# Block maxima of h laid out in rows of four with a gap, in a feed-forward and state-space kernel on eight cores

## The edit

The block maxima of h are stored as 11 rows of 4 with one unused element after each row, instead of 44 in a row. The scaling reads them so and writes 44 in a row. The reciprocal is written to a tile of its own instead of over the maxima. The duration that the plan assumes for the scaling goes from 100 to 165 ns, and the orders are planned anew with it.

```diff
-        h_step("DVE", 100, "scale", h("largest"), ("POOL", "h_step", i - 2, "rescale"))
+        h_step("DVE", 165, "scale", h("largest"), ("POOL", "h_step", i - 2, "rescale"))
...
-        h_scale, h_abs = sb("h_scale", [P, 2, HB]), sb("h_abs", [P, HB])
+        HG = 4
+
+        h_scale, h_inv, h_abs = sb("h_scale", [P, 2, HB]), sb("h_inv", [P, HB]), sb("h_abs", [P, HB // HG, HG + 1])
...
-        def grid_ops(src, dst, mag, absmax, scale, inv, n):
+        def grid_ops(src, dst, mag, absmax, scale, inv, n, grouped=None):
+            by_block = blocks(src) if grouped is None else blocks(src).rearrange("p (g n) b -> p g n b", n=grouped)
             return dict(
-                largest=lambda: V.tensor_reduce(absmax, blocks(src), AX.X, ALU.max, apply_absolute_value=True),
+                largest=lambda: V.tensor_reduce(absmax, by_block, AX.X, ALU.max, apply_absolute_value=True),
                 scale=lambda: V.tensor_scalar(scale, absmax, SIXTH_UP, TINY, ALU.mult, ALU.max),
                 inverse=lambda: V.reciprocal(inv, scale),
                 divide=lambda: V.tensor_tensor(blocks(dst), blocks(src), spread(inv, P, n), ALU.mult),
...
-                    ops = grid_ops(hm, hq, hm, h_abs[:, :], h_scale[:, i % 2, :], h_abs[:, :], HB)
+                    ops = grid_ops(hm, hq, hm, h_abs[:, :, 0:HG], h_scale[:, i % 2, :], h_inv[:, :], HB, grouped=HG)
```

## The program it belongs to

```python
def fp4_quant_dequant(x):          # blocks of 16 along the last dim
    xb = x.reshape(shape[:-1] + (shape[-1] // BLOCK, BLOCK))
    scale = jnp.max(jnp.abs(xb), axis=-1, keepdims=True) / 6.0
    scale = jnp.maximum(scale, jnp.float32(1e-12))
    xn = xb / scale
    idx = jnp.searchsorted(_MID, jnp.abs(xn))
    q = _GRID[idx] * jnp.sign(xn) * scale
    return q.reshape(shape)
...
def _L0_ffn_ref(x, w_gate, w_up, w_down):      # widths: D = 256, FF = 704
    gate = fp4_linear(x, w_gate)
    y = fp4_linear(x, w_up)
    h = jax.nn.silu(gate) * y
    return fp4_linear(h, w_down)
...
x = x + 0.5 * _L0_ffn_ref(_layernorm(x), ...)
x = x + _L0_attn_ref(_layernorm(x), ...)       # the state-space layer: convolution, scan over 1024 steps, gate
x = x + 0.5 * _L0_ffn_ref(_layernorm(x), ...)
```

## The kernel as it stood

| | before |
|---|---|
| times of three executions, us | 858.94, 880.67, 878.55 (median 878.55) |
| profiled execution, span, us | 855.7 (slowest of 8 cores, 853.3 to 855.7) |
| TensorE matmul busy | 748.7 us, 87% of the span |
| VectorE busy | 751.4 us, 88% |
| ScalarE busy | 571.8 us, 67% |
| GpSimd busy | 490.6 us, 57% |
| chain that ended last, by engine | PE 44%, DVE 19%, ACT 16%, issue 13%, POOL 1% |

### Its profile

One profiled execution on the slowest core, in us unless ns is written; L12 is line 12 of the kernel. 1 busy time (PEld: TensorE's weight loads), 2 busy tenths in 40 slices (PEclk: granted clock), 3 DMA queues, 4 the chain that ended last, 5 costly groups with the idle time before them and its releaser, 6 DMA issues.

```text
span 855.7 us, 10482 instructions; the slowest of 8 cores (853.3 to 855.7 us)
## 1 busy us (share of the span) xinstructions
PE 748.7 (87%) x3156; PEld 451.8 (53%) x3156; DVE 751.4 (88%) x1059; ACT 571.8 (67%) x1146; POOL 490.6 (57%) x357
## 2 busy tenths in 40 slices
PE   0579997888898989999798789988999998999997
PEld 0346545544445656555464447544555655656665
DVE  6688897989998799899889997899799899999883
ACT  3844667897778557978857666968767676663431
POOL 1624513687764966845579664645787677551321
PEclk9999998999999999999899899999999999999999
DMA  8100010111120020111110111011012111100000
GB/s 247 35 0 1 1 26 14 38 37 25 38 39 13 13 37 14 26 25 38 26 25 13 44 31 26 19 32 26 13 46 41 35 28 31 31 7 7 7 20 25
DMA packets 20392, 25.70 MB, mean 30 GB/s; under 512 B 5536, under 2 KB 11552, under 8 KB 20336
## 3 DMA queue, kind: packets, MB, share of 16 engines
q1 hardware_dynamic: 20336, 25.02, 12.8%
HBM read 22.79 MB, written 2.23 MB: 29 GB/s over the span
## 4 chain that ended last, share of the span: by engine, by line
PE 44%; DVE 19%; ACT 16%; issue 13%; POOL 1%; DVEq 0%; ACTq 0%; POOLq 0%
DVE state L1484 9%; PE ps L1352 9%; PE ps L1326 9%; PE ps L1274 8%; PE ps L1263 7%; ACT kept L1113 3%; ACT ps L1090 3%; PE ps L1301 2%; PE ps L1247 2%; DVE y L1506 2%; PE ps L1231 2%; PE ps L1280 1%; PE ps L1223 1%; PE ps L1335 1%; DVE conv L1431 1%
## 5 line engine op out<-in xcount | busy, mean ns | idle before, releaser
L894 POOL TENSOR_TENSOR state<-du,b_sb 128x1024 f32<-128x1024 f32 x128 | 307.2, 2421 | 134.3 <-PE ps L1263 125.7
L1484 DVE TENSOR_TENSOR_SCAN state<-ps,state 128x512 f32<-128x512 f32 x256 | 301.2, 1208 | 11.3 <-ACT ps L1090 10.7
L1090 ACT ACTIVATE ps<-delta,a_neg 128x511 f32<-128x511 f32 x256 | 175.4, 691 | 65.4 <-DVE state L1484 63.9
L1263 PE MATMUL ps<-ident,state 128*128 128x128 f32 x1024 | 163.1, 282 | 45.9 <-ACT kept L1113 30.1
L1263 PEld LDWEIGHTS ps<-ident,state 128*128 128x128 f32 x1024 | 118.7, 142 | 154.0 <-ACT kept L1113 74.9
L1274 PE MATMUL ps<-kept,ident 128*128 128x512 f32 x384 | 199.2, 602 | 0.0
L1326 PE MATMUL ps<-wgu,xqT 128*128 128x352 f32 x512 | 173.5, 470 | 8.4 <-ACT xqT L1128 3.0
L1113 ACT ACTIVATE kept<-ps,csb 128x512 f32<-128x512 f32 x192 | 131.2, 683 | 54.6 <-PE ps L1263 53.8
L1326 PEld LDWEIGHTS ps<-wgu,xqT 128*128 128x128 f32 x512 | 93.3, 193 | 68.9 <-issue 31.9
L1352 PE MATMUL ps<-wd,hqT 128*128 128x256 f32 (+1 forms) x384 | 102.3, 403 | 4.9 <-ACT hqT L1167 4.9
L927 POOL TENSOR_TENSOR hq<-hq,h_scale 128x704 f32<-128x704 f32 x32 | 48.0, 1499 | 97.1 <-DVE hq L647 97.1
(11 more groups left out here) (149 smaller groups left out, 1027.3 us busy)
## 6 DMA issues: line engine op xcount, KB each, us to landing
b_sb<-b_rows SPq DMA_DIRECT2D x64, 256.0 KB, 4.2
tokens<-in_L_attn_x SPq DMA_DIRECT2D x4, 512.0 KB, 10.7
out<-tokens SPq DMA_DIRECT2D x16, 128.0 KB, 1.7
win<-in_L_attn_w_in SPq DMA_DIRECT2D x1, 1024.0 KB, 10.9
y<-in_L_ffn_w_down SPq DMA_DIRECT2D x1, 704.0 KB, 10.4
delta<-in_L_ffn_w_gate SPq DMA_DIRECT2D x1, 512.0 KB, 5.7
du<-in_L_ffn_w_up SPq DMA_DIRECT2D x1, 512.0 KB, 10.2
wout<-in_L_attn_w_out SPq DMA_DIRECT2D x1, 512.0 KB, 9.2
```

The costliest lines, as they stand in the source:

```text
L894: ins = G.tensor_tensor(state[:, m % NST, of, :], du[:, u % 2, of, :], b_sb[:, m % NB, :].unsqueeze(1).to_broadcast([P, ND // 2, UT]), ALU ...
L1090: A.activation(decay[:, c % NDEC, 1:], delta[:, u % 2, d, 1:], ACT.Exp, scale=a_neg[:, d, n:n + 1])\
L1263: last = T.transpose(bank_of("turn_h", m, k)[:, d * P:(d + 1) * P], state[:, m % NST, d, k * P:(k + 1) * P], ident[:, :])
L1484: V.tensor_tensor_scan(state[:, m % NST, d, :], decay[:, c % NDEC, :], state[:, m % NST, d, :], 0.0, ALU.mult, ALU.add).then_inc(S["scan_d ...
```

## Expected

It took VectorE and TensorE as both nearly full (88% and 87%), the chain of waits passing between them. It summed 858.94 us plus 0.3 minus 1, plus or minus 8, yet predicted 862 us, range 849 to 882.

## Timing with the edit

Change in run time: +0.79%.

| | before | changed |
|---|---|---|
| median of five executions, us | 858.94 | 865.59 |
| ratio of the executions compared, 95% interval | 1 | 1.0079 (1.0057 to 1.0101) |
| span of the profiled execution, us | 855.7 | 865.7 |
| the same kernels once more, in a later run, ratio | 1 | 1.0090 (1.0054 to 1.0125) |

The kernel became about 0.8% slower, well inside 2% but clear of the noise.

What follows compares the result with a forecast made beforehand.

Steps and rivals of the forecast that it cites:

- The new plan: Orders on all engines, replanned for one changed duration: expected plus or minus 8 us, centred near nothing; called the larger term.
- the sum: Whole kernel: 858.94 us, plus 0.3 longer scaling, minus 1 shorter waits, plus or minus 8; predicted 862 us.
- the two times near 880 us: Whole kernel: two of three times before stood near 880 us, cited beside the sum.
- The strongest way to the other side: Middle stages: new order makes TensorE wait for h, 2.5% worse, 881 us against 859; slower outcome given 0.10.
- The gapped read costs 30 to 65 ns each: VectorE's 32 scalings of h: reading 11 rows of 4 with a gap adds 1.0 to 2.1 us in all.
- The maxima and the reciprocal stay: VectorE's feed-forward tiles: maxima (876 ns) and reciprocal (422 ns) taken as unchanged, with the same number of elements.
- the reciprocal's own tile frees nothing earlier: VectorE's feed-forward tiles: no instruction is freed earlier, as the next tile's maxima still wait for the division.
- What the long scalings wait for cannot be said: Scaling on VectorE, 4.9 us above 32 x 0.18: cause unknown, as GpSimd worked beside an undelayed one at 243 us.
- If the gapped read waits less: Scaling on VectorE: another way to memory could free up to 3 to 4 us there, 1 to 2 at the end.

## Review

### Why the prediction missed, and where

**The main cause of the outcome is the new order of the steps, not the layout.** With the old layout kept and only the assumed duration changed from 100 to 165 ns, which replans every engine, the kernel took 1.0163 (1.0141 to 1.0185) of the time before. With the new layout kept and the old order restored it took 1.0003 (0.9987 to 1.0019). The two together are the change: 1.0079. Averaged over executions, the order costs 13.7 us on the slowest core with the old layout (870.3 against 856.6 us), and in that order the new layout gives about half of it back. With the new layout in both orders it costs 7.1 to 8.1 us (863.5 and 864.5 in two measurements against 856.4). Why this order is the slower one stays open; the runs show only its marks, told below.

Point by point:

- *The new plan would be worth plus or minus 8 us, centred near nothing.* This is the step that failed. The term was rightly named as the largest, but no row stood behind its centre, and the sum took it at nothing. It came to plus 13.7 us with the old layout, outside the 8, and to plus 7.1 to 8.1 us with the new one, at its edge. Four orders were timed with the new layout, and they lie between 0.9934 and 1.0079 of before, 5.5 us below to 7.1 us above the old order on the slowest core. So a width of 8 us held there and was too narrow with the old layout; the centre is what the sum had wrong.
- *The sum gives 862 us, in a range of 849 to 882.* The terms as stated (858.94, plus 0.3, minus 1) add up to 858.2 us. The 862 stands 3.8 us above that by no term, with only the two times near 880 us beside it. That the range held the measured 865.59 us owes something to luck: its upper side was wide because of those two times, and the layout happened to offset part of the order's cost.
- *The strongest way to the other side: the new order makes TensorE wait for h in the middle stages, 881 us.* The order did turn out slower and TensorE did idle longer, but hardly for h, and the cost was smaller: 13.7 us by the order alone and 6.7 us by the whole change, against 22. Averaged over the eight cores of the profiled executions, between 430 and 476 us VectorE idles 2.2 us in the kernel before and 6.9 in the changed one, and between 637 and 780 us TensorE idles 7.6 and 13.5 us. TensorE's largest waits in that second stretch, on the slowest core (us in total, times, longest us), first before, then changed:

```profile
PE ps L1263 <- DVE y L1506: 3.3, 6, 1.4
PE ps L1263 <- ACT kept L1113: 3.1, 6, 0.8
```

```profile
PE ps L1265 <- ACT kept L1115: 6.5, 8, 1.3
PE ps L1265 <- DVE y L1508: 6.1, 7, 3.0
```

  Both are steps of the state-space layer. For the steps of h (hm and hqT) TensorE waits, averaged over the cores, at most 0.3 us there in either kernel, and over the whole span 14.9 us before and 17.3 changed. The waits of GpSimd for the state transposes grew from 125.7 to 153.9 us. They are a mark of the order (153.2 with the order alone, 125.8 with the layout alone); whether any of these waits passes the cost on was not tested.
- *The gapped read costs 30 to 65 ns each, 1.0 to 2.1 us in all.* It cost 12 ns (180 to 192 ns median), 0.4 us in all. The plan's figures were taken for a measurement; the plan's 100 ns had never been the duration (154 ns was the shortest of the 32). The sum itself put only 0.3 us on it.
- *The maxima and the reciprocal stay, and the reciprocal's own tile frees nothing earlier.* Right: 876 and 879 ns, 422 and 420 ns. With the own tile kept, 22 rows of 2 in place of 11 rows of 4, and the old order, the average core took 854.6 us against 854.4 in the kernel before.
- *What the long scalings wait for cannot be said, since GpSimd was at work beside a short one at 243 us.* A misread row. The timeline merges neighbouring instructions of a line into one row, and GpSimd's row of two products from 237.41 us was read as if it reached the next one. In a narrower window its last product and the one after it read:

```profile
239.72 2.35 POOL L894 TENSOR_TENSOR state<-du,b_sb 128x1024 f32<-128x1024 f32 x1
244.85 2.66 POOL L894 TENSOR_TENSOR state<-du,b_sb 128x1024 f32<-128x1024 f32 x1 [2.78 <-PE ps L1263]
```

  GpSimd was idle from 242.07 to 244.85 us, and the scaling at 243.13 us took 0.18 us. It was evidence for the cause and was taken as evidence against it. All five scalings over 300 ns in the kernel before end within 0.05 us behind the end of a GpSimd instruction that was running when they began, on every core. With that seen, the gain in the scaling would have been the whole excess of 4.9 us over 32 of 0.18 us; measured, its total fell by 4.6 us.
- *If the gapped read waits less, that frees 3 to 4 us of VectorE and 1 to 2 us of the end.* It does wait less. With the layout alone VectorE's busy time fell by 6.3 us (751.4 to 745.1) and the average core gained 2.6 us (854.3 to 851.6), both more than forecast. The slowest of eight, which is the metric, gained nothing that can be measured (856.6 to 856.4). The prediction had no term for this. The cores spread further apart (8.5 us within an execution against 4.9): those at a granted clock of 0.990 or above took 847 to 851 us, those at 0.982 or below 854 to 859. In the new order the layout is worth more: 4.4 us on the average core (866.0 to 861.6), 5.8 to 6.8 us on the slowest (870.3 to 864.5 and 863.5 in two measurements). In the profiled execution with the layout alone three cores kept a granted clock of 1.00 from 120 to 160 us and ended at 847.5 to 847.9 us; the slowest had 0.87 there and ended at 856.9 us. Why the slowest core does not share the gain in the old order stays open beyond that.

What freed the scaling is how its rows are cut, not the gap. Read as 11 rows of 4 and written as 44, it never waits: longest 199 ns. Read as 22 rows of 2 with a gap and written as 44, it waits up to 2218 ns, as with 44 and 44 (2191 ns). The Trainium skill, "VectorE: DVE Perf Modes", section "Mode 2×_2P — use both read ports for one tensor", says that a VectorE instruction with one tensor source in SBUF works on both halves of it at once through two read ports, if the outermost dimension is even on both sides, or odd and equal. By that rule 44 and 44, and 22 and 44, take both ports, and 11 and 44 does not; the three measurements agree. No run here tried another odd count, or 11 rows on both sides. The Trainium skill, "SBUF — State Buffer", section "Who interferes with whom", says that this mode's second port pair is shared with GpSimd, that whichever engine issues first holds it for a whole instruction, and that the other waits. The long scalings, each ending within 0.05 us behind a GpSimd instruction, agree.

### What to carry to other kernels

A change that alters a duration in a planned kernel is two changes. Time the new code in the old order and the new order with the old code before judging either; here they gave 1.0003 and 1.0163. Where a search picks the order and four assumed durations of one 0.19 us step give 0.9934 to 1.0079, time several draws and keep the best one. And a very short VectorE instruction whose longest is ten times its median deserves a look at what GpSimd is doing at its end. Here a reading in 11 rows of 4 with 44 elements written cost 12 ns and removed the waits, though with the old order the slowest core gained nothing by it. The scaling of x in the same kernel has such waits too (median 168 ns, longest 2016 ns, 10.8 us in all) and was left as it is; no run tried it.

### What the runs showed of the hardware that was not expected

- The scaling of 44 elements took 180 ns (median) with 44 read and 44 written, and 192 ns with 11 rows of 4 read: for so short an instruction reading one row of 44 saves 12 ns, and the waits that came with it made 5 of 32 longer than 300 ns, the longest 2191 ns.
- Of the 6.3 us by which VectorE's busy time fell in the old order with the new layout, 4.6 us are the scaling's. In the new order the scaling gave back 5.1 us (11.2 to 6.1), but busy time fell only from 755.8 to 753.2 us: averaged over the cores, the scaling of x and the first rounding step of xq, which are unchanged, took 1.7 and 1.6 us more in all. One such place is at 705 us on the slowest core: with the old layout the scaling of h took 2299 ns there, with the new one the scaling of x, two instructions on, took 1712 ns, and both end within 0.05 us behind a GpSimd instruction. There the wait moved to the next scaling.
- In the executions with the layout alone the slowest of the eight cores nearly always had a lower granted clock than the average one (0.974 to 0.982 in eight of nine, against 0.987). It is no mark of the layout: 12 of 21 executions of the kernel before and all four with the order alone have the slowest core at 0.982 or below. The slowest core stayed where it was while the average core gained 0.3%.
